# Graph layers: theta_K-1 applied after the second sweep's product, and x turned through HBM by squares

**Profile.** The page is one execution under the profiler, slowest core; times in us unless marked ns, Lnnn a source line. Parts: engine busy times, 40 slices in busy tenths (PEclk is TensorE's granted clock), DMA queues, the critical chain, the costliest instruction groups (busy, mean ns, idle before and its releaser), DMA issues.

```text
span 960.1 us, 12918 instructions
## 1 busy us (share of the span) xinstructions
PE 946.1 (99%) x4164; PEld 755.3 (79%) x4164; DVE 693.0 (72%) x856; ACT 499.5 (52%) x620; POOL 33.8 (4%) x43
## 2 busy tenths in 40 slices
PE   7999999999999999999999999999999999999998
PEld 3466778888887788888888888888888888888887
DVE  5999989998986665555476665556765556588996
ACT  2266567656555454344454444345454444567874
POOL 0111012010110000000000000000000000000000
PEclk9999999999999999999999999999999999999999
DMA  8998888887674576676658666575676666669992
GB/s 339 407 388 315 341 321 350 292 309 254 230 241 155 198 260 230 221 251 220 200 177 309 235 232 224 191 239 189 230 266 222 229 239 227 201 215 325 402 405 109
DMA packets 83887, 249.30 MB, mean 260 GB/s; under 512 B 9200, under 2 KB 23024, under 8 KB 83824
## 3 DMA queue, kind: packets, MB, share of 16 engines
q1 hardware_dynamic: 76032, 232.10, 68.0%
q0 software_dynamic: 3520, 14.16, 4.1%
q10 hardware_dynamic: 4272, 2.23, 0.8%
HBM read 241.63 MB, written 6.82 MB: 259 GB/s over the span
## 4 chain that ended last, share of the span: by engine, by line
PE 95%; DMA 2%; DVE 1%; ACT 1%; SPq 0%; issue 0%; ACTq 0%; DVEq 0%
PE p_cur L937 17%; PE p_cur L939 17%; PE p_cur L938 17%; PE p_next L937 11%; PE p_next L939 11%; PE p_next L938 11%; PE p_cur L922 5%; DMA raw<-a_pieces 2%; PE p_first L1020 1%; PE p_rows L975 1%; PE p_turn L1009 1%; PE p_deg L986 1%; PE p_cur L960 1%; PE p_cur L959 1%; PE p_cur L961 1%; ACT a_hi L465 0%
## 5 line engine op out<-in xcount | busy, mean ns | idle before, releaser
L635 DVE TENSOR_TENSOR a_lo<-raw,a_hi 128x1024 fp32r<-128x1024 f32 x377 | 456.7, 1232 | 226.4 <-ACT a_hi L465 220.7
L465 ACT ACTIVATE a_hi<-raw 128x1024 fp32r<-128x1024 f32 x377 | 387.4, 1054 | 323.8 <-PE p_next L939 303.9
L937 PE MATMUL p_cur<-a_hi,v_hi 128*128 128x512 f32 x740 | 294.7, 398 | 0.6 <-issue 0.4
L939 PE MATMUL p_cur<-a_hi,v_lo 128*128 128x512 f32 x740 | 288.7, 390 | 0.0
L938 PE MATMUL p_cur<-a_lo,v_hi 128*128 128x512 f32 x740 | 288.3, 390 | 0.0
L937 PE MATMUL p_next<-a_hi,v_hi 128*128 128x512 f32 x448 | 177.8, 397 | 2.1 <-DVE v_lo L733 1.1
L939 PE MATMUL p_next<-a_hi,v_lo 128*128 128x512 f32 x448 | 174.6, 390 | 0.0
L938 PE MATMUL p_next<-a_lo,v_hi 128*128 128x512 f32 x448 | 174.4, 389 | 0.0
L937 PEld LDWEIGHTS p_cur<-a_hi,v_hi 128*128 128x128 f32 x740 | 139.0, 188 | 32.1 <-issue 3.8
L938 PEld LDWEIGHTS p_cur<-a_lo,v_hi 128*128 128x128 f32 x740 | 139.0, 188 | 31.0 <-issue 2.6
L939 PEld LDWEIGHTS p_cur<-a_hi,v_lo 128*128 128x128 f32 x740 | 138.9, 188 | 29.4
(11 more groups left out here) (127 smaller groups left out, 401.7 us busy)
## 6 DMA issues: line engine op xcount, KB each, us to landing
raw<-a_pieces SPq DMA_DIRECT2D x415, 512.0 KB, 4.8
nodes<-a_nodes POOLq DMA_DIRECT2D x12, 512.0 KB, 4.8
nodes<-a_nodes POOLq DMA_DIRECT2D x8, 640.0 KB, 6.6
bounce<-nat SPq DMA_DIRECT2D x18, 256.0 KB, 2.0
nat<-bounce SPq DMA_DIRECT2D x72, 64.0 KB, 2.0
vt<-x_t SPq DMA_DIRECT2D x8, 256.0 KB, 6.6
yt<-x_nat SPq DMA_DIRECT2D x7, 256.0 KB, 10.0
out<-nat ACTq DMA_DIRECT2D x7, 256.0 KB, 8.4
```

Of the source, the lines that this page charges most:

```text
L465: nc.scalar.activation(a_hi[:, slot(i), :], raw[:, i % RAW_SLOTS, :], ACT.Copy).then_inc(hi_ready, 1)
L635: nc.vector.tensor_tensor(a_lo[:, slot(i), :], raw[:, i % RAW_SLOTS, :], a_hi[:, slot(i), :].bitcast(F32), ALU.subtract).then_inc(lo_ready, 1)
L937: nc.tensor.matmul(bank[:], vh, hi, start=starts and t == 0, stop=False)
L939: ins = nc.tensor.matmul(bank[:], vl, hi, start=False, stop=ends and t == PT - 1)
```

**Starting point.**

- time, median of 3 runs: 963.15 us (962.59 to 963.96)
- the profiled execution: its time, its span: 962.32 us, 960.1 us
- TensorE matmul busy: 946.1 us (99%), 4164 instructions
- weight loads: 755.3 us (79%)
- VectorE busy: 693.0 us (72%)
- ScalarE busy: 499.5 us (52%)
- GpSimd busy: 33.8 us (4%)
- HBM: 241.63 MB read, 6.82 MB written, 259 GB/s over the span
- granted TensorE clock: 1.0 of full speed

**Reference program.**

```python
# adj (A): 4096 x 4096, x: 4096 x 128, float32
# layer 0
A1 = a * A + (1 - a) * I
x0 = relu((A1 @ x) / A1.sum(axis=1)[:, None] @ W.T + b)
x  = layernorm(x + x0)
# layer 1: Chebyshev, K = 5
T0, T1 = x, A @ x
T2 = 2 A @ T1 - T0;  T3 = 2 A @ T2 - T1;  T4 = 2 A @ T3 - T2
x  = layernorm(x + sum_k coeff[k] * T_k @ theta[k])
```

**Change tried.** The vector of the second sweep is now the normalised x itself, so that TensorE neither turns x nor multiplies it with theta[4] in the first sweep. The normalisation writes `yt` (x by nodes) directly. When a row of the second sweep is joined, a new stage `mix` puts x theta[3] + (A x) theta[4] into a bank of its own with two plain float32 products (`add_term` is the first of them), ScalarE copies it to `vt`, and the turning goes on from there. theta[3] is no longer halved for this. x is still needed turned, for the theta terms: seven rows of it go through HBM by squares (`xsq`, `xland`), three of them while the first sweep ends and four in the second; the last row is turned by TensorE (`xturn`). The staging buffer in HBM is doubled, squares and tiles lie in the same half of `nat`, landings are waited for at 5 or 6 steps in place of 9, and the diagonal blocks of rows NB+1 to NB+3 open the second sweep (before: NB+1 and NB+2). In the last row of the first sweep the stages of ScalarE and VectorE are spread otherwise.

```diff
                 blocks += [(g, n, m, twice) for m in before]
-                if g == NB + 2:
-                    own = [(NB + 1, NB - 2, NB - 2, False), (g, n, n, False)]
+                if g == NB + 3:
+                    own = [(q, NB - 1 - q % NB, NB - 1 - q % NB, False) for q in range(NB + 1, NB + 4)]
                     rest = [x for x in blocks if x[0] >= NB and x not in own]
                     blocks = [x for x in blocks if x[0] < NB] + own + rest
...
         if kind == "cur" and h == steps[pc["g"]]["last"]:
             g = pc["g"]
-            if pc["s"] == 0:
+            if g == NB - 2:
+                stages = CLOSING[0] + [(1, "xsq", 5), (8, "xland", 5), (9, "xsq", 4), (16, "xland", 4),
+                                       (17, "xsq", 6), (24, "xland", 6)]
+            elif pc["s"] == 0:
                 stages = CLOSING_FIRST if g == 0 else CLOSING_LAST if g == NB - 1 else CLOSING[0]
             elif g == len(steps) - 1:
                 stages = [(0, "tail")]
+            elif by_queue(g) and pc["s"] == 1:
+                stages = [(1, "mix"), (3, "turn"), (7, "land")]
+                if NB + 2 <= g <= NB + 5:
+                    stages += [(8, "xsq", NB + 5 - g), (15, "xland", NB + 5 - g)]
             elif by_queue(g):
-                stages = [(1, "turn"), (9, "land")]
+                stages = [(1, "turn"), (6, "land")]
+            elif pc["s"] == 1:
+                stages = [(1, "mix"), (2, "turn")]
             else:
                 stages = CLOSING[2 if pc["s"] == SWEEPS - 1 else 1]
-            closing.extend((pos + d, (stage, g)) for d, stage in stages)
+            closing.extend((pos + st[0], (st[1], st[2] if len(st) > 2 else g)) for st in stages)
+            closing.sort(key=lambda it: it[0])
     for h, pc in enumerate(pieces):
...
 CLOSING = [
-    [(0, "deg"), (4, "w"), (6, "dev"), (7, "rstd"), (11, "norm"), (15, "turn"), (19, "first")],
+    [(0, "deg"), (4, "w"), (6, "dev"), (7, "rstd"), (11, "norm"), (13, "first")],
     [(2, "turn")],
     [(3, "turn"), (5, "dev"), (5, "rstd"), (8, "norm")],
 ]
-CLOSING_FIRST = [(0, "deg"), (4, "w"), (6, "dev"), (7, "rstd"), (9, "norm"), (12, "turn"), (14, "first")]
-CLOSING_LAST = [(0, "deg"), (1, "w"), (1, "dev"), (1, "rstd"), (1, "norm"), (4, "turn"), (5, "first")]
+CLOSING_FIRST = [(0, "deg"), (4, "w"), (6, "dev"), (7, "rstd"), (9, "norm"), (11, "first")]
+CLOSING_LAST = [(0, "deg"), (1, "w"), (1, "rstd"), (4, "dev"), (4, "norm"), (5, "first"), (7, "xturn")]
...
+    jobs, job_due, at = [], {}, 0
+    for kind, i in order:
+        if kind == "cur":
+            at = i
+        elif kind == "xsq" or kind == "turn" and by_queue(i):
+            job_due.setdefault(at + RAW_SLOTS + AHEAD, []).append(len(jobs))
+            jobs.append((kind, i))
+    job_at = {job: k for k, job in enumerate(jobs)}
...
-    term_rows = sorted((g for g in range(NB + 3, FINAL)), key=lambda g: steps[g]["first"])
+    term_start = {g: steps[g]["last"] + 1 if g < 2 * NB else steps[g]["first"] for g in range(NB + 4, FINAL) if g != 2 * NB - 1}
+    term_rows = sorted(term_start, key=lambda g: term_start[g])
     term_at = {g: k for k, g in enumerate(term_rows)}
-    term_split = {steps[g]["first"] - 5: g for g in term_rows}
-    theta_split = steps[NB + 1]["last"]
+    term_split = {term_start[g] - 5: g for g in term_rows}
+    theta_split = steps[NB + 2]["last"]
...
-        p_tile = [p_turn, p_first, p_rows, p_next[1]]
+        p_deg = ps("p_deg", [P, BLK])
+        p_mix = p_deg
+        p_tile = [p_turn, p_open, p_rows, p_next[1]]
...
         @block.sync
         def _(sp):
-            def move_squares(g):
-                k = queue_at[g]
+            def move_squares(k):
                 sp.wait_ge(squares_turned, k + 1)
-                if k == 0:
-                    sp.wait_ge(turned, turned_due[NB])
-                else:
-                    sp.wait_ge(v_lo_ready, queue_rows[k - 1] + 1)
-                sp.dma_start(bounce, squares).then_inc(bounced, 16)
+                if k >= 2:
+                    wait_landed(sp, k - 1)
+                sp.dma_start(bounce[k % 2], squares(k)).then_inc(bounced, 16)
                 sp.wait_ge(bounced, 16 * (k + 1))
                 for c in range(NSQ):
                     sp.dma_start(
...
                     ).then_inc(landed, 16)
             for i, pc in enumerate(pieces):
-                for g in queue_rows:
-                    if i == steps[g]["last"] + RAW_SLOTS + AHEAD:
-                        move_squares(g)
+                for k in job_due.get(i, []):
+                    move_squares(k)
                 if i >= RAW_SLOTS:
                     old = pieces[i - RAW_SLOTS]
                     if old["s"] == 0 and not old["by_node"]:
...
                 act.wait_ge(rstd_ready, q + 1)
                 for t in range(MT):
-                    nc.scalar.activation(nat[:, q % 2, t4(t)], src[:, t4(t)], ACT.Identity, bias=shift[:, t:t + 1],
+                    dst = yt[:, tile(q, t)] if q < NB else nat[:, q % 2, t4(t)]
+                    nc.scalar.activation(dst, src[:, t4(t)], ACT.Identity, bias=shift[:, t:t + 1],
                                          scale=rstd[:, t:t + 1]).then_inc(nat_ready, 1)
...
                     act.wait_ge(nat_ready, MT * (q + 1))
                     act.dma_start(out[n], nat[:, q % 2, :].rearrange("p (t f) -> p t f", t=MT)).then_inc(stored[q % 2], 16)
-                elif kind == "turn" and s == 0:
-                    act.wait_ge(turned, turned_due[g])
-                    nc.scalar.copy(yt[:, col(n)], p_turn[:]).then_inc(vt_copied, 1)
                 elif kind == "first":
-                    act.wait_ge(first_done, g + 1)
-                    nc.scalar.activation(v_hi[:, 1, col(n)], p_first[:], ACT.Copy).then_inc(v_hi_ready, 1)
+                    act.wait_ge(nat_ready, MT * (g + 1))
+                    nc.scalar.activation(v_hi[:, 1, col(n)], yt[:, col(n)], ACT.Copy).then_inc(v_hi_ready, 1)
+                elif kind == "xturn":
+                    act.wait_ge(turned, 1)
+                    act.wait_ge(v_lo_ready, g + 1)
+                    nc.scalar.copy(yt[:, col(n)], p_turn[:]).then_inc(xt_copied, 1)
+                elif kind == "xland":
+                    k = job_at["xsq", g]
+                    wait_landed(act, k + 1)
+                    act.wait_ge(v_lo_ready, g + 1)
+                    nc.scalar.activation(by_square(yt[:, col(n)]), landed_tiles(k), ACT.Copy).then_inc(xt_copied, 1)
+                elif kind == "mix":
+                    act.wait_ge(mix_done, g - NB + 1)
+                    nc.scalar.activation(vt[:, 1, col(n)], p_mix[:], ACT.Copy).then_inc(mixed, 1)
                 elif kind == "land":
-                    wait_landed(act, queue_at[g] + 1)
-                    nc.scalar.activation(by_square(v_hi[:, (s + 1) % 2, col(n)]),
-                                         tiles.rearrange("p (c t e) -> p c t e", t=MT, c=NSQ),
+                    k = job_at["turn", g]
+                    wait_landed(act, k + 1)
+                    nc.scalar.activation(by_square(v_hi[:, (s + 1) % 2, col(n)]), landed_tiles(k),
                                          ACT.Copy).then_inc(v_hi_ready, 1)
-                elif kind == "turn" and s < SWEEPS - 1 and g not in queue_at:
+                elif kind == "turn" and s < SWEEPS - 1 and not by_queue(g):
                     act.wait_ge(turned, turned_due[g])
                     nc.scalar.activation(v_hi[:, (s + 1) % 2, col(n)], p_turn[:], ACT.Copy).then_inc(v_hi_ready, 1)
...
+                    nc.vector.tensor_tensor(by_square(v_lo[:, (s + 1) % 2, col(n)]), landed_tiles(job_at["turn", g]),
                                             high.bitcast(F32), ALU.subtract).then_inc(v_lo_ready, 1)
                     return
-                src = p_first[:] if s == 0 else p_turn[:]
...
                         nc.vector.tensor_scalar(th[:, 1, :], th[:, 1, :], COEFF[1] / 2, None, ALU.mult)
-                        nc.vector.tensor_scalar(th[:, 3, :], th[:, 3, :], COEFF[3] / 2, None, ALU.mult)
+                        nc.vector.tensor_scalar(th[:, 3, :], th[:, 3, :], COEFF[3], None, ALU.mult)
...
-                elif kind == "turn" and g in queue_at:
-                    k, s, n = queue_at[g], steps[g]["s"], steps[g]["n"]
-                    dve.wait_ge(joined, g + 1)
-                    if k == 0:
-                        dve.wait_ge(turned, turned_due[NB])
+                elif kind == "xsq" or kind == "turn" and by_queue(g):
+                    k, s, n = job_at[kind, g], steps[g]["s"], steps[g]["n"]
+                    if kind == "xsq":
+                        dve.wait_ge(nat_ready, MT * (g + 1))
+                    elif s == 1:
+                        dve.wait_ge(mixed, g - NB + 1)
                     else:
-                        wait_landed(dve, k)
-                    nc.vector.transpose(squares.rearrange("p (c t e) -> p c t e", t=MT, c=NSQ),
```

(104 more changed lines are left out.)

15 lines of the change are left out of this document (7 added, 8 removed).

**Estimate beforehand.** TensorE, busy in 99% of the span, was taken as the bound, priced by distances between starts. Queue -3.8, waits -2, second-sweep chain +1.5 and first-sweep limit +2 gave -2.3 us, so about 960.8 us, range 956 to 966.

**Effect.** The edit hardly moved the run time (+0.32%).

The changed kernel takes 966.18 us (median of 22 runs, 963.03 to 968.99) against 963.24 us (962.26 to 964.16, 22 runs): a ratio of 1.0032, 95% interval 1.0025 to 1.0039. It is slower by 0.3%, where -2.3 us was forecast. Its spread, 6.0 us, is three times that of the kernel before, 1.9 us.

A forecast was written before the change was run, and what follows sets the result against it.

The forecast's parts named there:

- Queue sum: TensorE's queue over both sweeps: -11.7 us removed, +0.5 one transposed row, +7.0 float32 products, +0.4 x terms, so -3.8 us.
- 1.46 was priced: First sweep, TensorE work removed per row: four transposes at 0.50 us and the last theta's product at 0.96 us.
- 0.87 us for each: Second sweep: each full-width float32 product shifts TensorE's queue 0.46 us and slows the next matmul 0.41 us.
- 2 us of waits gone between the first and the second sweep: Credit of 2 us: the vector leaves the normalisation directly and a further block stands before its use.
- all three waits: TensorE's waits between first and second sweep: 0.70 us for the normalisation, 0.40 for the copy of x, 0.99 for a v_lo.
- I charge 2 us: First sweep: VectorE and the loads come close to setting the pace, so 2 us of the 11.7 is not given back.
- I charge 1.5 us: Rows that end the second sweep: the chain gets a mix and a copy more, costing 1.5 us.
- Moves through HBM have slack: Seven moves through HBM add DVE transposes and scalar copies later, where both have slack; no time charged.
- The strongest other way: First sweep returns only half of 11.7 us; second pays 7.4 us and waits for mixes: about 966 us; slower 0.28.

**Why the forecast of a gain was wrong.**

**The main cause: at every row of the second sweep TensorE waits for a join that VectorE starts late.** The new stage that applies the last theta (`mix`) reads the row's joined product, and the plan puts it one use of a piece (1.4 us) behind the row's last product. The engines follow one order, and in VectorE's queue the split of the piece four further on (1.23 us) stood ahead of the join (0.7 us). The eight mixes start 5.9 us too late in sum, and another 0.6 us goes in the first products behind such a wait: 6.5 us, where 1.5 us had been charged. With nothing changed but the join ahead of the split, the second sweep got 6.4 us shorter and the kernel took 961.27 us: the ratio to the kernel before went from 1.0032 (slower) to 0.9974 (faster, 0.9964 to 0.9984). The Trainium skill, "PSUM — Partial Sum Buffer", section "Engine vs sequencer instructions", says that the queues of ScalarE, VectorE and GpSimd are strict FIFO; the trace agrees: the join started at 402.81 us, when the split begun at 401.67 us was ending (1.23 us by its record).

**The second cause: the first sweep gave 3.9 us of the 9.8 that it could give.** With the whole column sums, the last degree product came 3.9 us earlier than before; with the column sums cut to an eighth in both kernels it came 9.8 us earlier, and the kernel before did not gain from the cut there. By the medians of the times it is 4.4 us that this cut gives the changed kernel beyond what it gives the kernel before. VectorE was busy 93% of the time from 40 to 290 us before the change and 95% after it, but that share does not say where the loss is: four of the seven distances between rows got shorter by all that the work taken from TensorE was worth there, 1.3 to 1.4 us, and in one of these VectorE was busy 98% of the time. Of the 5.9 us, 3.5 are in one row, from 166 to 205 us, where VectorE was busy 93% of the time. There VectorE waited 1.25 us for GpSimd's half_sum and 2.42 us for a high part from ScalarE, which had stood 4.47 us at a landing, and then had too little slack to catch up: a sum and a split took it 2.3 us from one sum's start to the next, and a piece used once is 1.4 us of TensorE. Both sides are needed. With 12 of 14 MB of the transfers for the sums by node gone, 2.6 us came back in that row; with the column sums cut and all the transfers in place, the whole loss did, although ScalarE still stood at landings. Whether the landings or ScalarE's order in front of them is to blame is open.

The changed kernel's times also spread more (6.0 against 1.9 us). In 6 of its 22 executions the granted clock was 0.997 or 0.998 on the mean, and their median is 968.5 us; the other 16 have 965.9 us. All 44 executions of the kernel before in the later sets were at 0.999 or 1.000. The one execution traced with a low clock (joins first, first sweep unchanged) shows TensorE waiting 1.15 us for a half_sum of 5.58 us, and then a clock of 0.50 that made the row 1.6 us longer. That the other slow executions lost their time in the same way is likely and not shown; the median of those at 0.999 and more is still 2.6 us above the kernel before, so this isn't the main cause.

Step by step:

- *Queue sum, -3.8 us: what TensorE's queue loses in the first sweep less what it gains in the second.* Right. The first sweep's part is 10.2 us for seven rows by the forecast, and 9.8 us with VectorE's work out of the way. Of these, 0.3 us is an earlier start, so a row gives 1.36 us where 1.46 was priced. A mix on its own takes 1.31 us up to the next start and slows the next product by 0.41 us: 1.72 us for two float32 products, so the 0.87 us for each is right.
- *2 us of waits gone between the first and the second sweep.* The mechanism was right and the size too low: all three waits are gone, a fourth of 1.1 us behind them too, and by the distances between starts the four were 3.9 us. With the joins first and the column sums cut, the kernel took 954.5 us, 7.6 us less than the kernel before with the same cut (4 runs, and another set of runs for the partner); queue sum and these waits say 7.7.
- *"I charge 2 us" for a first sweep that VectorE and the loads hold.* The mechanism was named, and the size was wrong: 5.9 us in the traces, 4.4 us by the medians. The busy shares that were quoted for it (39.01 of 40 us, 19.00 of 20) don't tell the size. In the row where most of it was lost, what took VectorE's slack were waits for other engines, and the charge had no term for those.
- *"I charge 1.5 us" for a mix and a copy more in the rows that end the second sweep.* This is the step that failed and turned the sign: the charge for the chain behind a row's last product was put at the end of the second sweep, and what it cost was 6.5 us over all eight rows. Only the rows' ends as a chain were priced, not the order of VectorE's queue at them. In the kernel before, nothing on TensorE read a join so soon: its turn by TensorE came a piece later, and six of the eight rows left over VectorE and HBM.
- *Moves through HBM have slack.* Right as far as it shows: from the turn of the second sweep's last row to the end it is 476.5 us before and 476.2 us after, and with the joins first TensorE waits for nothing from 300 to 485 us. The seven moves were not taken out by themselves.
- *The strongest other way, about 966 us.* This is what came out, 966.18 us, and by the two mechanisms named there, of which the waits for the mixes were the larger part. The closeness of the number is in part luck: half of the first sweep's work kept would be 5.9 us, as in the traces, but the sentence had no size for the waits, and the gone waits were put too low. It should have had more weight than 0.28, and the range, which ended at 966, should have held its time with room.
- *The sum over the traces.* -3.8 of queue, -3.9 of waits gone, +6.5 at the mixes and +5.9 in the first sweep make +4.7 us; the spans are 4.3 us apart.

**What to carry to other kernels.**

When work moves from one stage of a kernel to another, price the stage that receives it by the other engines' queues: for each new reader, find in the in-order queue of the engine that feeds it what stands ahead of the feeding instruction, and compare that with the filler work between. When the engine that sets the pace is relieved, look at how far the next engine can fall behind, row by row and not by its busy share: here a row with VectorE at 98% gave its whole gain, and one at 93% was 2.2 us longer than before, because VectorE had waited for two other engines and no longer had the slack to hide it. A wait of a few tenths behind each row hides behind a busy share of 98 to 99%, since a matmul's busy time includes its latency; the distance between starts shows it.

**What the runs showed of the hardware.**

A plain float32 product of 128x512 is two instructions 0.43 us apart, and the fast product behind it is followed after 0.64 instead of 0.23 us, so the cost of two of them is 1.72 us and not the 1.31 us up to the next start.

The granted clock of TensorE fell to 0.50 (1.2 GHz) in one trace, that of the changed kernel with the joins first, from about 205.4 to 208.6 us. Ahead of it TensorE had stood still from 203.3 to 204.5 us and then done only products with one column. Products of 128x512 went from 0.23 to 0.43 us apart, and their records from 0.39 to 0.63 us.

GpSimd's half_sum, the same 128x512 addition each time, took from 1.27 to 4.47 us (mean 2.8 us in the changed kernel, 2.2 us before), and 1.75 us with short column sums in the kernel before. With the joins first, and the first sweep unchanged, one took 5.58 us. One of 4.47 us ran from 160.69 to 165.16 us, with three splits of VectorE beside it, and the next row's column sum waited 1.25 us for it. The Trainium skill, "SBUF — State Buffer", section "Who interferes with whom", says that a VectorE instruction with two inputs in SBUF contends with a GpSimd instruction that reads SBUF; the direction agrees, as half_sum shortens when VectorE's two-input additions do (2.8 to 2.0 us on the mean in the changed kernel). No run separates its share in the 5.9 us.
